# A graph network on one core: scatter one-hots kept in DRAM, and another order of the message passes

## The diff under test

The destination one-hots that the stage of counts builds are stored to DRAM, and the edge layers load them instead of building them again. The stage of counts has four one-hot buffers instead of two, laid over other tensors. In the edge layers Abs runs ahead of the clamp, Exp runs in two halves (the one behind Abs first), the sum and the product of a group stand behind each other in one step, and messages and scatter one-hots have four buffers.

```diff
+            def kept(a, j):
+                t, n = tiles(j)
+                return dst_onehots[bass.ds((a * TB + t) * (P * P), n * (P * P))].rearrange("(p e) -> p e", p=P)
+
+            def store(a, j):
+                ne, n = group_rows(j)[1], tiles(j)[1]
+                sp.wait_ge(s_aoh, a * GA + (j + 1))
+                sp.dma_start(kept(a, j), ao[j][:, ne:ne + n, :].rearrange("p t d -> p (t d)")).then_inc(s_ast[j], 16)
...
+                def load_dst(a, j):
+                    n = tiles(j)[1]
+                    if w or not (isinstance(a, int) and a == 0):
+                        sp.wait_ge(s_scf, a * GA + (w * NG + j - 1))
+                    sp.dma_start(ohd[:, j, 0:n, :].rearrange("p t d -> p (t d)"), kept(a, j)).then_inc(s_hd[j], 16)
...
                 with sp.Fori(0, B - 1) as p:
                     for j in range(GA):
                         load(p + 1, j)
+                        load_dst(p if j < 2 else p + 1, (j + 2) % GA)
...
                     act.wait_ge(s_m, f)
+                    a_.activation(logs(u, n, 1).rearrange("p (t c) -> p t c", t=n), pre(u, n)[:, :, C:H], ACT.Abs).then_inc(s_abs, 1)
+                    act.wait_ge(s_abs, f)
+                    a_.activation(logs(u, n, 1), logs(u, n, 1), ACT.Exp, scale=-1.0).then_inc(s_ea, 1)
                     act.wait_ge(s_cap, f)
-                    a_.activation(logs(u, n, 1).rearrange("p (t c) -> p t c", t=n), pre(u, n)[:, :, C:H], ACT.Abs).then_inc(s_ea, 1)
-                    act.wait_ge(s_ea, a * (2 * GA) + (w * NG * 2 + 2 * j + 1))
-                    a_.activation(logs(u, n), logs(u, n), ACT.Exp, scale=-1.0).then_inc(s_ea, 1)
+                    a_.activation(logs(u, n, 0), logs(u, n, 0), ACT.Exp, scale=-1.0).then_inc(s_ea, 1)
...
             def onehots(a, j):
                 at, ne = group_rows(j)
                 u, n = j % 2, ne + tiles(j)[1]
-                dve.wait_ge(s_aps, a * GA + (j + 1))
-                v.tensor_tensor(ao[:, u, 0:n, :].rearrange("p e (l j) -> p e l j", j=2), over2(iota_h[:, 0:P], n),
+                if not isinstance(a, int):
+                    dve.wait_ge(s_aps, a * GA + (j - 1))
+                    dve.wait_ge(s_ast[j], a * 16)
+                v.tensor_tensor(ao[j][:, 0:n, :].rearrange("p e (l j) -> p e l j", j=2), over2(iota_h[:, 0:P], n),
                                 lxd[:, bass.ds(a * ROW + at, n), :].unsqueeze(2).broadcast_to([P, n, P // 2, 2]), ALU.is_equal).then_inc(s_aoh, 1)
...
-            c.up(v.memset(extra[:, :, :], 0.0))
             c.up(v.memset(arena[:, B * B * L:ARENA], 0.0))
             dve.wait_ge(s_aev, NG + 2)
+            for j in range(GA):
+                dve.wait_ge(s_ast[j], 16 * B)
+            c.up(v.memset(extra[:, :, :], 0.0))
...
+                def step(a, j, ua, ahead):
+
+                    u, n = j % 2, tiles(j)[1]
+                    f = a * GA + (w * NG + j + 1)
+                    first = isinstance(a, int) and a * GA + j == 0
+                    dve.wait_ge(s_abs, f)
                     v.tensor_scalar(logs(u, n, 0).rearrange("p (t c) -> p t c", t=n), pre(u, n)[:, :, 0:C], -CAP, None, ALU.max).then_inc(s_cap, 1)
+                    if not first:
+                        leave_message(a - 1 if j == 0 else a, (j - 1) % GA)
+                    if j == GA - 1 and not (isinstance(a, int) and a == 0):
+                        add_sums(a - 1, 1 - ua)
                     if ahead is not None:
                         lanes_onehot(ahead, (j + 2) % GA)
+                    dve.wait_ge(s_act, f)
                     v.scalar_tensor_tensor(logs(u, n, 1).rearrange("p (t c) -> p t c", t=n), pre(u, n)[:, :, C:H], 0.0,
                                            logs(u, n, 1).rearrange("p (t c) -> p t c", t=n), ALU.max, ALU.add).then_inc(s_prf, 1)
+                    dve.wait_ge(s_sgm, f)
+                    if w or not (isinstance(a, int) and a == 0):
+                        dve.wait_ge(s_scf, a * GA + (w * NG + j - 1))
+                    dve.wait_ge(s_prf, f + 2)
+                    v.tensor_tensor(part(j, n, 0), logs(u, n, 1), gate(u, n), ALU.mult).then_inc(s_m, 1)
+
+                def leave_message(a, j):
+
+                    n = tiles(j)[1]
+                    dve.wait_ge(s_m, a * GA + (w * NG + j + 3))
+                    v.tensor_tensor(part(j, n, 1), part(j, n, 0), top(part(j, n, 0)), ALU.subtract).then_inc(s_r, 1)
```

More of the change, by code:

```diff
@@ L81, in gnn_kernel @@
     lane_rows = nc.dram_tensor("lane_rows", (B * ROW * P,), bf16, kind="Internal").ap()
-    dst_lanes_kept = nc.dram_tensor("dst_lanes_kept", (P, ST), bf16, kind="Internal").ap()
+    dst_onehots = nc.dram_tensor("dst_onehots", (ST * P * P,), bf16, kind="Internal").ap()
     ctx = ExitStack()
@@ L210, in gnn_kernel @@
         PQ = carve(2 * B * 3 * H, bf16).rearrange("p (b e k h) -> p b e k h", e=2, b=B, k=3)
-        dle = carve(ST, bf16)
-        dlp = carve(2 * ST, bf16).rearrange("p (t j) -> p t j", j=2)
         lbc = carve(2 * (NE + MT) * P, bf16).rearrange("p (u e) -> p u e", u=2)
         osT = carve(2 * (NE + MT) * P, bf16).rearrange("p (u e l) -> p u e l", u=2, e=NE + MT)
-        ohd = carve(2 * MT * P, bf16).rearrange("p (u t d) -> p u t d", u=2, t=MT)
-        ew = carve(2 * 6 * MT * C, f32).rearrange("p (u k e) -> p u k e", u=2, k=6)
+        ohd = carve(GA * MT * P, bf16).rearrange("p (j t d) -> p j t d", j=GA, t=MT)
+        ew = carve(2 * 3 * MT * C, f32).rearrange("p (u k e) -> p u k e", u=2, k=3)
+        msg = carve(GA * 3 * MT * C, f32).rearrange("p (j k e) -> p j k e", j=GA, k=3)
         hTc = carve(2 * DB * P, f32, C + 1).rearrange("p (u e) -> p u e", u=2)
@@ L230, in gnn_kernel @@
         lxd = gs[:, :, :, :].rearrange("p b k c -> p (b k c)")[:, 0:2 * B * ROW].rearrange("p (e j) -> p e j", j=2)
-        ao = l1[:, :, :].rearrange("p b h -> p (b h)").bitcast(bf16).rearrange("p (u e l) -> p u e l", u=2, l=P)
         w1 = sb("w1", [C, H], f32)
@@ L249, in gnn_kernel @@
         ovl = sb("ovl", [P, 2], f32)
-        hTa = sb("hTa", [C, DB * P], f32)
-        hTb = sb("hTb", [P, DB * P], f32)
+        both = sb("both", [P, DB * (P + H + P)], f32)
+        hTa = both[0:C, DB * (P + H):DB * (P + H + P)]
+        hTb = both[:, 0:DB * P]
         sumc = sb("sumc", [P, DB, C], f32)
         degp = sumc[:, :, :].rearrange("p b c -> p (b c)")[:, 0:NG]
-        hidc = sb("hidc", [P, DB, H], f32)
+        hidc = both[:, DB * P:DB * (P + H)].rearrange("p (b h) -> p b h", b=DB)
         shared = hidc[:, :, :].rearrange("p b h -> p (b h)")[:, 0:B * PAIRS].rearrange("p (g a k) -> p g a k", a=5, k=PAIRS)
@@ L259, in gnn_kernel @@
         ovm = sb("ovm", [P, H], f32)
+        l1h = l1[:, :, :].rearrange("p b h -> p (b h)").bitcast(bf16)
+        AOH = (NE - 2 + GT) * P
+        ao = [l1h[:, 0:AOH], extra[:, :, :].rearrange("p b c -> p (b c)").bitcast(bf16)[:, 0:AOH],
+              both.bitcast(bf16)[:, 0:AOH], l1h[:, AOH:AOH + (NE + MT) * P]]
+        ao = [v.rearrange("p (e l) -> p e l", l=P) for v in ao]
         l1w = l1[0:L, :, :].rearrange("p b h -> p (b h)")
@@ L302, in gnn_kernel @@
         s_fp = sem("s_fp")
-        s_fr = sem("s_fr")
-        s_fq = sem("s_fq")
         s_fu = sem("s_fu")
@@ L315, in gnn_kernel @@
         s_fb = sem("s_fb")
-        s_hold = sem("s_hold")
         s_c = sem("s_c")
@@ L770, in gnn_kernel @@
         s_r2 = sem("s_r2")
-        s_oh2 = sem("s_oh2")
         s_red = sem("s_red")
-        s_ae = sem("s_ae")
         s_lxd = sem("s_lxd")
@@ L810, in gnn_kernel @@
         s_act = sem("s_act")
-        s_sg = sem("s_sg")
         s_sgm = sem("s_sgm")
@@ L817, in gnn_kernel @@
         s_ea = sem("s_ea")
+        s_abs = sem("s_abs")
         s_c2 = sem("s_c2")
@@ L847, in gnn_kernel @@
         s_or = sem("s_or")
-        s_dls = sem("s_dls")
-        s_dll = sem("s_dll")
+        s_ast = [sem(f"s_ast{j}") for j in range(GA)]
+        s_hd = [sem(f"s_hd{j}") for j in range(GA)]
         s_fin = sem("s_fin")
@@ L883, in gate, with part, message @@
             return ew[:, u, 2, 0:n * C]
-        def part(u, n, k):
-            return ew[:, u, 3 + k, 0:n * C]
+        def part(j, n, k):
+            return msg[:, j, k, 0:n * C]
         def top(v):
             return v.bitcast(bf16)[:, 1::2]
-        def message(u, t):
-            return ew[:, u, 3:6, t * C:(t + 1) * C].bitcast(bf16)[:, :, 1::2]
+        def message(j, t):
+            return msg[:, j, :, t * C:(t + 1) * C].bitcast(bf16)[:, :, 1::2]
         def group_rows(j):
@@ L940, in overflow @@
                     sp.dma_start(ovt[:, :], slots[bass.ds(SLOTS + j * P, P)].rearrange("(p o) -> p o", o=1)).then_inc(s_ovin[u], 16)
-            sp.dma_start(dst_lanes_kept, dl).then_inc(s_dls, 16)
             sp.wait_ge(s_lout, 16)
+            def kept(a, j):
[6 more added lines that the diff above has]
+            for j in range(GA):
+                store(0, j)
+            with sp.Fori(0, B - 1) as p:
+                for j in range(GA):
+                    store(p + 1, j)
```

(46 more changed lines are left out.)

## What the kernel has to compute

```python
def _cgconv(x, edge_index, Wf, bf, Ws, bs):
    j, i = (edge_index[0], edge_index[1])
    z = jnp.concatenate([x[i], x[j]], axis=-1)
    m = jax.nn.sigmoid(z @ Wf + bf) * jax.nn.softplus(z @ Ws + bs)
    agg = jax.ops.segment_sum(m, i, num_segments=x.shape[0])
    return x + agg
...
h = jax.nn.relu(_cgconv(x, edge_index, Wf1, bf1, Ws1, bs1))
return jax.nn.relu(_cgconv(h, edge_index, Wf2, bf2, Ws2, bs2))
```

## The kernel as it stood

| what | value |
|---|---|
| time of the profiled execution | 1947.13 us |
| its span | 1945.3 us |
| mean granted TensorE clock | 0.938 |
| busy: PE, PEld, DVE | 1587.7, 1488.4, 1622.4 us (82%, 77%, 83%) |
| busy: ACT, POOL | 964.0, 339.0 us (50%, 17%) |
| product L1672, split L1674, sum L1686 (DVE) | 785, 794, 789 ns mean of 200 |
| one-hots of the gather L1627 (DVE) | 947 ns mean of 200 |
| block sums L1653 and L1656 (DVE) | 348 and 225 ns mean |
| Abs L1115 (ACT) | 680 ns mean of 200 |
| load of lane numbers, 672 KB, issue to landing | 3.9 us median |

### One profiled run, no edit

One profiled execution on the slowest core, in us unless ns is written; L12 is line 12 of the kernel. 1 busy time (PEld: TensorE's weight loads), 2 busy tenths in 40 slices (PEclk: granted clock), 3 DMA queues, 4 the chain that ended last, 5 costly groups with the idle time before them and its releaser, 6 DMA issues.

```text
span 1945.3 us, 60150 instructions
## 1 busy us (share of the span) xinstructions
PE 1587.7 (82%) x24760; PEld 1488.4 (77%) x24763; DVE 1622.4 (83%) x2238; ACT 964.0 (50%) x1166; POOL 339.0 (17%) x209
## 2 busy tenths in 40 slices
PE   3346766467769889899999999999899999999995
PEld 2335655356669889888898998989788998989895
DVE  8889999799963443557999999999679999999996
ACT  0100000155531101026777777777567777777774
POOL 0000000000000000002333333333213333333332
PEclk9988778789989889879999999999899999999997
DMA  2000000000000000013434443443134334443441
GB/s 67 0 1 2 0 0 0 19 0 0 0 1 1 2 1 1 2 36 135 148 136 149 147 149 136 144 150 141 52 121 151 140 139 149 147 143 140 150 147 48
DMA packets 37941, 150.44 MB, mean 77 GB/s; under 512 B 10863, under 2 KB 11703, under 8 KB 37869
## 3 DMA queue, kind: packets, MB, share of 16 engines
q1 hardware_dynamic: 37869, 149.39, 21.7%
HBM read 146.48 MB, written 2.89 MB: 77 GB/s over the span
## 4 chain that ended last, share of the span: by engine, by line
issue 45%; PE 21%; DVE 18%; POOL 12%; ACT 2%; DVEq 1%; POOLq 0%; DMA 0%; ACTq 0%
POOL arena L989 12%; PE ps L1195 11%; DVE l L1423 4%; PE ps L1176 2%; DVE arena L664 2%; DVE arena L668 2%; PE ps L1289 2%; DVE arena L656 1%; DVE arena L598 1%; PE ps L1260 1%; PE ps L427 1%; DVE arena L590 1%; PE ps L1212 1%; PE ps L1179 1%; PE ps L1308 0%
## 5 line engine op out<-in xcount | busy, mean ns | idle before, releaser
L1308 PE MATMUL ps<-arena 128*128 128x128 bf16 x7500 | 729.1, 219 | 62.4 <-DVE arena L1686 62.4
L1311 PE MATMUL ps<-arena 128*128 (+1 forms) x5700 | 630.6, 219 | 0.0
L989 POOL TENSOR_TENSOR arena<-arena 128x576 f32<-128x576 f32 x200 | 336.4, 1682 | 1575.9 <-DVE arena L1674 1575.9
L1308 PEld LDWEIGHTS ps<-arena 128*128 128x128 bf16 x7500 | 493.4, 98 | 97.8 <-DVE arena L1686 61.2
L1311 PEld LDWEIGHTS ps<-arena 128*128 128x128 bf16 x5700 | 400.8, 98 | 1.3
L1119 ACT ACTIVATE arena<-arena 128x1152 f32<-128x1152 f32 x200 | 244.1, 1220 | 6.3
L1117 ACT ACTIVATE arena<-arena 128x1152 f32<-128x1152 f32 x200 | 244.0, 1220 | 6.4
L1115 ACT ACTIVATE arena<-ps 128x576 f32<-128x576 f32 x200 | 136.0, 680 | 222.2 <-DVE arena L1662 222.2
L1195 PE MATMUL ps<-gs,arena 128*128 128x192 bf16 x2500 | 223.8, 252 | 25.7 <-DVEq L1511 25.7
L1195 PEld LDWEIGHTS ps<-gs,arena 128*128 128x128 f16 x2500 | 215.7, 101 | 28.9 <-DVEq L1510 26.4
L1323 PE MATMUL ps<-arena 128*128 128x192 bf16 x1900 | 206.1, 254 | 13.0 <-POOL arena L989 13.0
(11 more groups left out here) (217 smaller groups left out, 1432.7 us busy)
## 6 DMA issues: line engine op xcount, KB each, us to landing
arena<-lane_rows SPq DMA_DIRECT2D x150, 672.0 KB, 3.9
arena<-lane_rows SPq DMA_DIRECT2D x50, 800.0 KB, 4.1
xh<-in_x SPq DMA_DIRECT2D x1, 781.2 KB
out_x<-xh SPq DMA_DIRECT2D x1, 781.2 KB
lane_rows<-gs SPq DMA_DIRECT2D x1, 550.0 KB
slots<-tab SPq DMA_DIRECT2D x1, 475.0 KB, 2.9
slots<-tab SPq DMA_DIRECT2D x1, 391.0 KB, 3.6
arena<-in_dst SPq DMA_DIRECT2D x1, 390.6 KB
```

Of the source, the lines that this page charges most:

```text
L989: g.tensor_tensor(part(j % 2, n, 2), part(j % 2, n, 1), top(part(j % 2, n, 1)), ALU.subtract).then_inc(s_r2, 1)
L1308: t_.matmul(o, w_, PQ[:, b, 1, k, :], start=i == 0 and k == 0, stop=False)
L1311: last = t_.matmul(o, osT[:, u, ne + t, :], r, start=False, stop=k == 2)
```

## Forecast, written ahead of the run

The prediction took TensorE's own work, 4.6 us per group, to set the edge layers' pace after the change. Its sum was 1943 - 55 (idle won) + 3 (last stores, memset) = 1891 us; it forecast 1890 us, between 1868 and 1918 us.

## On the chip

The edit saved 3.7% of the run time.

The changed kernel takes 1874.27 us (median of 4 runs, 1873.29 to 1875.13) against 1945.74 us before (median of 4 runs, 1943.14 to 1948.66): a ratio of 0.9632, with a 95% interval from 0.9613 to 0.9651.

The account below looks back on a forecast made before the run.

Parts of the forecast that it names:

- the chain clamp, Abs, Exp, Ln: Edge layers before: VectorE's float pass waits for Ln behind this chain, VectorE and ScalarE taking turns; TensorE idles 62.4 us.
- TensorE would set the pace, nearly without gaps: Edge layers after: TensorE's own work, 4.6 us per group, exceeds the new Ln-to-Ln loop, some 4.45 us with hand-overs.
- 55 of the 62.4 us: Edge layers: the part of TensorE's idle time ahead of the gathers counted as won, 55 us.
- the last stores and the moved memset: End of the stage of counts: waiting for them was to add about 3 us.
- no stall: Stage of counts: stores of about 300 KB have three groups, 4.9 us, to land; a larger load lands in 3.9 us.
- The strongest way to a slower kernel: Stage of counts: stores land in 8 us or more, VectorE waits, 80 us added, 1970 us; chance of slower 0.10.
- the block sums at 573 ns: Edge layers: a quarter of 573 ns per group, within VectorE's remaining work of about 4.24 us.

## Looking back

### Why the time fell by 71 us where 53 us were forecast

**The cause, as measured.** Before the change the edge layers ran at 4.98 us per group, and two limits lay side by side there: the closed loop of sum, clamp, Abs, Exp and Ln between VectorE and ScalarE, and VectorE's own work. With the scatter one-hots taken off VectorE alone the kernel took 1913.1 us, 34 us less; VectorE then waited 152.4 us for Ln in place of 46.1 us. With the new ScalarE order alone it took 1917.5 us, 30 us less; VectorE was then busy 96% and waited 2.5 us in all ahead of the sum. With both, but without the one step for sum and product and the four message buffers, it took 1862.0 us, 85.5 us less, and TensorE was busy 99.6%. Each half takes away one limit and runs into the other; only together do they hand the pace to TensorE. The whole change, with one step for sum and product and four message buffers on top, gave back 12 us of that.

**What bounds the layers before.** The prediction named the chain clamp, Abs, Exp, Ln ahead of the sum, with VectorE and ScalarE taking turns. That was half of it. Had the chain alone set the pace, the one-hots would have been free to stay, and shortening the chain alone would have brought most of the gain; it brought 30 of 85 us. The rows to read were there: VectorE's passes add up to 947 + 782 + 785 + 794 + 786 + 789 + 143 = 5026 ns per group (their records overlap at the ends, and VectorE is busy 93% of 4.98 us, 4.64 us), beside a chain of 789 + 782 + 680 + 1220 + 1220 = 4691 ns plus the hand-overs. Two sums this near to each other and to the pace are two limits. The runs with one of them removed put both at the same size: 4.83 us per group with the one-hots off VectorE, where the loop is left, and 4.83 us with the new ScalarE order, where VectorE's work is left. Before the change the sum followed Ln directly in 106 of 200 groups and VectorE's own work in the others, and so the pace was slower than either limit, 4.98 us.

**What bounds them after.** The prediction said that TensorE would set the pace, nearly without gaps. With a third of the gather left out the kernel fell to 1846.6 us, so TensorE's work is on the path; but the gaps did not all close. TensorE is busy 98%, at 4.64 us per group, where 4.53 us is reached with the block sums moved ahead of the split (TensorE busy for all of 300 us). With the third of the gather left out, the loop of VectorE and ScalarE, with a held block sum in it once in four groups, ran at 4.52 us. So in the changed kernel too two limits of nearly one size stand side by side, TensorE's work and this loop.

**The gain in the edge layers: the step that failed.** The sum counted 55 of the 62.4 us of TensorE's idle time ahead of the gathers as won. The layers became 68 us shorter, though that idle time fell by only 45 us, to 17.3 us. So the term was mis-sized: 55 us counted, 68 us measured. The idle column of the matmuls is no measure of the pace here. A gather matmul's record lasts 219 ns while a new one starts every 56 ns, and the scatter's are 254 ns long and 90 ns apart, so when the gather has to wait, the end of the scatter still shows as busy. In the timeline, the mean time from the start of the last scatter matmul to that of the first gather matmul was 0.52 us before (80 changes between 1500 and 1900 us) and 0.22 us after (82 between 1450 and 1830 us): 0.30 us per group, 60 us over 200 groups. The column of the weight loads ahead of the gathers would have been nearer: its idle time fell from 97.8 to 35.2 us, by 63 us. The 8 us that are left of the 68 us lie for the most part in the scatter: in the same stretches its matmuls start 90 ns apart before and 86 ns after, some 8 times per group, about 7 us over 200 groups, and they keep TensorE busy 206.1 us before and 196.9 us after. Where the one-hots are built on VectorE it is 206.1 us, also with the new ScalarE order alone; where they are loaded, 196.9 to 197.5 us. Why is not shown. The groups before, then after:

```profile
L1308 PEld LDWEIGHTS ps<-arena 128*128 128x128 bf16 x7500 | 493.4, 98 | 97.8 <-DVE arena L1686 61.2
L1323 PE MATMUL ps<-arena 128*128 128x192 bf16 x1900 | 206.1, 254 | 13.0 <-POOL arena L989 13.0
```

```profile
L1334 PEld LDWEIGHTS ps<-arena 128*128 128x128 bf16 x7500 | 498.0, 98 | 35.2 <-DVE arena L1699 25.0
L1349 PE MATMUL ps<-arena 128*128 128x192 bf16 x1900 | 196.9, 248 | 11.9 <-POOL arena L1014 11.9
```

**The stage of counts.** The prediction added 3 us for the last stores and the moved memset, and expected no stall. There was no stall: stores of about 300 KB land in 2.1 to 2.2 us, where 4.9 us were to be had. The added 3 us were there as a wait of 2.9 us of the memset for the last store, but not as a loss: the one-hots of the stage, with four buffers, are 2.3 us quicker (151.8 us from the start of the first to that of the last, in place of 154.1 us, and 151.8 us in every kernel with the stores), and the memset starts at 550.4 us, 0.8 us earlier than before. The first gather starts 4.3 us earlier than before, which the sum had not counted; in the other kernels that store the one-hots it starts 2 to 3 us earlier. The strongest way to a slower kernel, stores that land in 8 us or more, did not come about.

**What the prediction left out.** It priced the block sums at 573 ns, their cost before, in their new place too. There the row add of 64 columns stands behind the split that releases GpSimd's pass over the same message, and takes 875 ns in place of 225 ns. The sum behind it comes late, once in four groups, by 0.47 us behind Ln in place of 0.03 us. With nothing but the sums moved ahead of the split the add fell to 225 ns and the kernel to 1854.2 us: the collision costs 20 us. So the middle of the forecast was 16 us too high as the balance of two misses of opposite sign: about 36 us of gain not counted (1890 against 1854 us), and 20 us of loss not foreseen. That the time lies inside the range is luck to this extent: without the loss it would have been 1854 us, below the range.

On the hold, the Trainium skill says on the page SBUF — State Buffer, section "Who interferes with whom", that a VectorE instruction with two SBUF inputs contends with a GpSimd instruction that reads SBUF, and it calls what they share an exclusive lock. This trace agrees for the row add: one starts at 1702.10 us, inside GpSimd's pass, and ends 0.09 us behind it, and 48 of the 50 do the same. Had the rule been held against the new order of VectorE's passes, it would have pointed at this place; its price, 650 ns for one add of 64 columns, is the trace's.

### What to carry to other kernels

Before a change that relieves one engine or shortens one chain, add up both, the passes of the busiest engine and the closed loop between engines, and set them beside the measured pace: where both lie near the pace, either half of the work alone brings only a part (34 and 30 us here), and both together bring more than the sum of the two (85 us). Price a won wait on TensorE by the time between the starts of matmuls on either side of it and not by the idle column of the matmuls. When passes change places on VectorE, look at which of them now runs beside a GpSimd pass; a small one in the wrong place can hold up the whole loop.

### What the runs showed of the hardware

GpSimd's pass over 128x576 float32 takes 1147 ns on average in the kernel with the loaded one-hots and the new ScalarE order alone, where VectorE's sum from PSUM runs beside it, and 1783 ns in the changed kernel with the block sums moved ahead of the split, where VectorE's lane one-hots run beside it. The groups by form, of the first and of the second:

```profile
L1014 POOL TENSOR_TENSOR arena<-arena 128x576 f32<-128x576 f32 x150 | 172.0, 1147 | 1413.5 <-DVE arena L1701 1413.5
```

```profile
L1014 POOL TENSOR_TENSOR arena<-arena 128x576 f32<-128x576 f32 x150 | 267.5, 1783 | 1328.1 <-DVE arena L1711 1328.1
```

The slower passes cost nothing that shows: TensorE waits 11.9 us for GpSimd ahead of the scatter in both kernels, and the one with the slower passes is the fastest with the whole gather. The load of the one-hots took the share of the DMA engines in the edge layers from 0.40 to 0.66 and from 144 to 223 GB/s, while the loads of lane numbers beside it (672 KB) landed in the same 3.9 us as before.
